# Two early loads, the second block of x and the K weights, issued from ScalarE's queue instead of SyncE's

**Profile.** How to read it: one execution, slowest core, us unless ns; L and a number is a source line. 1 busy time by engine, 2 the same in 40 slices (tenths; PEclk the granted TensorE clock), 3 DMA queues, 4 the chain that set the end, 5 groups by cost and what they waited for, 6 DMA issues and landing times.

```text
span 88.3 us, 1465 instructions; the slowest of 8 cores (86.5 to 88.3 us)
## 1 busy us (share of the span) xinstructions
PE 77.3 (88%) x521; PEld 59.2 (67%) x522; DVE 70.2 (80%) x164; ACT 52.4 (59%) x95; POOL 28.8 (33%) x44
## 2 busy tenths in 40 slices
PE   4994989999699998999999988999999999999200
PEld 1351979998479666673366356837999999999100
DVE  4546883899876999999999984779999999552980
ACT  5014752425999999999569555964992552263110
POOL 7920179500054699999960000000000000000040
PEclk9999999999999999999999999999999999999985
DMA  1889999999999999998000000000000000000003
GB/s 16 242 113 348 305 274 367 340 334 334 338 353 329 337 348 331 388 310 314 41 0 0 0 0 0 7 0 0 0 0 0 0 7 0 0 0 0 0 0 119
DMA packets 2598, 13.01 MB, mean 147 GB/s; under 512 B 288, under 2 KB 800, under 8 KB 1696
## 3 DMA queue, kind: packets, MB, share of 16 engines
q1 hardware_dynamic: 2448, 12.80, 45.1%
q10 hardware_dynamic: 144, 0.13, 0.4%
HBM read 12.66 MB, written 0.26 MB: 146 GB/s over the span
## 4 chain that ended last, share of the span: by engine, by line
issue 46%; PE 19%; DVE 17%; DMA 6%; POOL 4%; ACT 3%; POOLq 1%; SPq 1%; DVEq 0%
PE ps L773 6%; DMA x<-x 6%; DVE mx L626 4%; PE ps L866 4%; POOL gul L366 4%; PE ps L896 3%; PE ps L768 2%; DVE ms L635 2%; DVE rope_sum L586 2%; DVE kT L599 1%; PE ps L874 1%; DVE rope_sum L583 1%; POOLq L114 1%; PE ps L965 1%; ACT kT L412 1%
## 5 line engine op out<-in xcount | busy, mean ns | idle before, releaser
L366 POOL TENSOR_TENSOR gul<-gu_raw,guh 128x256 fp32r<-128x256 f32 x24 | 17.9, 779 | 9.8 <-ACT guh L405 7.5
L626 DVE TENSOR_REDUCE mx<-ps 128x1 f32<-128x512 f32 (+3 forms) x24 | 13.0, 594 | 1.5 <-PE ps L874 1.3
L369 POOL TENSOR_SCALAR away<-last_q,mv 128x256 f32<-128x256 int8 x1 | 1.1, 1082 | 38.9 <-DVE mv L545 38.9
L472 ACT ACTIVATE probs<-ps 128x384 f32<-128x384 f32 (+1 forms) x24 | 11.6, 534 | 2.6 <-PE ps L902 2.4
L896 PE MATMUL ps<-qT,kT 128*128 128x256 f32 (+2 forms) x32 | 10.9, 392 | 0.0
L866 PE MATMUL ps<-kT,qT 128*128 128x512 f32 (+2 forms) x24 | 9.0, 397 | 0.7 <-ACT qT L419 0.7
L816 PE MATMUL ps<-warm 128*128 128x512 bf16 x22 | 7.7, 504 | 1.4 <-POOL warm L329 1.3
L896 PEld LDWEIGHTS ps<-qT,kT 128*128 128x128 f32 x32 | 5.4, 190 | 3.4 <-ACT probs L472 2.5
L1006 PE MATMUL ps<-gul,x2h 128*128 128x384 f32 (+2 forms) x32 | 7.6, 319 | 0.0
L405 ACT ACTIVATE guh<-gu_raw 128x768 fp32r<-128x768 f32 x8 | 6.6, 841 | 0.0
L643 DVE TENSOR_TENSOR wdl<-wd_raw,wdh 128x1536 fp32r<-128x1536 f32 (+1 forms) x4 | 6.5, 1622 | 0.1
(11 more groups left out here) (122 smaller groups left out, 189.8 us busy)
## 6 DMA issues: line engine op xcount, KB each, us to landing
gu_raw<-gu SPq DMA_DIRECT2D x2, 1536.0 KB, 16.9
wd_raw<-wd SPq DMA_DIRECT2D x1, 2816.0 KB, 15.5
gu_raw<-gu SPq DMA_DIRECT2D x1, 1408.0 KB, 24.7
x<-x SPq DMA_DIRECT2D x4, 256.0 KB, 6.0
wq<-wq SPq DMA_DIRECT2D x1, 1024.0 KB, 9.7
wo_raw<-wo SPq DMA_DIRECT2D x1, 1024.0 KB, 21.4
gu_raw<-gu SPq DMA_DIRECT2D x1, 1024.0 KB, 27.5
wk<-wk SPq DMA_DIRECT2D x1, 256.0 KB, 6.3
```

The source lines that it names most:

```text
L366: ins = pool.tensor_tensor(lo[:, cols], raw[:, cols], hi[:, cols], ALU.subtract)
L472: act.activation(probs[half][:, 2 * pair + e, o:end], ps[:, S_BANK[n % len(S_BANK)], 0:end - o], ACT.Exp, scale=float(SCALE)).then_inc(exp ...
L626: dve.tensor_reduce(mx[j][:, qb, heads[0]:heads[-1] + 1], bank(max_bank(u))[:, 0:(qb + 1) * P * len(heads)].rearrange("p (e n) -> p e n", ...
```

**Timings so far.**

| what | before |
|---|---|
| time, median of 3 runs | 90.11 us |
| profiled execution, its own time | 90.3 us |
| its span, slowest core (all cores) | 88.3 us (86.5 to 88.3) |
| TensorE, VectorE, ScalarE, GpSimd busy | 88%, 80%, 59%, 33% |
| granted TensorE clock, mean of the slowest core | 0.983 |
| bytes on SyncE's queue (q1), on ScalarE's (q10) | 12.80 MB, 0.13 MB |

**Computes.**

```python
x = x + _layernorm(_L0_attn_ref(_layernorm(x), Wq, Wk, Wv, Wo))
x = x + _layernorm(_L0_ffn_ref(_layernorm(x), w_gate, w_up, w_down))
# attention: q, k, v = h @ Wq.T, h @ Wk.T, h @ Wv.T; rope on q and k;
#   probs = softmax(causal(q k^T / sqrt(16))); out = (probs @ v) @ Wo.T
# ffn: inter = silu(gate(h/128)) * up(h/128), rounded to int8;
#   out = down(inter), rounded to int8
```

**Change tried.** The loads of x block 1 and of wk leave SyncE's program and become the first two instructions of ScalarE's, ahead of the load of its table. The semaphores that they raise are the same.

```diff
         def _(sp):
             sp.dma_start(x[:, 0, :], x_in[0]).then_inc(x_loaded[0], 16)
             sp.dma_start(tab[:, T_EYE:T_END], tables[:, T_EYE:T_END]).then_inc(eye_loaded, 16)
-            sp.dma_start(x[:, 1, :], x_in[1]).then_inc(x_loaded[1], 16)
-            sp.dma_start(wk[:, :, :], wk_in).then_inc(wk_loaded, 16)
             sp.dma_start(x[:, 2, :], x_in[2]).then_inc(x_loaded[2], 16)
...
+            act.dma_start(x[:, 1, :], x_in[1]).then_inc(x_loaded[1], 16)
+            act.dma_start(wk[:, :, :], wk_in).then_inc(wk_loaded, 16)
             act.preload_act_table(ACT.Sqrt)
```

**Estimate beforehand.** The prediction took the arrival of x, not arithmetic, to bound the first 12 us. Of 1.25 us saved at block 1, 0.5 us remains: 90.11 - 0.5 = 89.6 us; it predicted 89.65 us, range 89.0 to 90.5 us.

**After the run.** Slower: a run takes 2.2% more time than it did.

| | before | after |
|---|---|---|
| median | 90.12 us (4 runs) | 92.27 us (4 runs, 91.52 to 93.48) |
| ratio of the times | | 1.0223, 95% interval 1.0157 to 1.0289 |
| profiled execution: time, span | 90.3 us, 88.3 us | 91.66 us, 89.6 us |
| spans of the eight cores | 86.5 to 88.3 us | 85.8 to 89.6 us |

The kernel became about 2.2% slower. The ratios compare undisturbed executions only: of the kernel before they leave out, among others, 10 of 27 executions in the later sessions, which took 91.4 to 92.3 us, each with a core whose mean granted clock was under 0.974, as all four executions of the changed kernel had.

A forecast was written before the change was run, and what follows sets the result against it.

The forecast's parts named there:

- Removing the wait for block 1: TensorE, block 1's transposes: they start at about 7.4 us, 1.25 us sooner, of which 0.5 us remains at block 2.
- block 2 would land as before: Block 2's transfer: the same bytes stand ahead of it, so its landing is unchanged and 11.17 - 10.66 = 0.5 us remains.
- 0.65 us of room: Q projection, starting at 14.34 us: wq lands at 13.7 us, so starting up to 0.65 us sooner is possible.
- The slower way: Blocks 0 and 1 share 16 DMA engines; block 0 lands about 1.5 us later, 0.4 us slack goes, time about 90.7 us.
- no bytes are added: DMA loads: the change moves two issues of about 0.43 us each to ScalarE's queue without adding bytes.
- ScalarE's table load: Start of ScalarE's program: it moves back some 0.9 us, ending near 2.9 us; first use is at 4.95 us, so free.

**Why the prediction was wrong.**

**The outcome and its main cause.** 89.65 us was predicted with a range of 89.0 to 90.5, and 92.27 us was measured, 1.0223 times before (1.0157 to 1.0289). The main cause is that block 0 of x, which everything waits for first, no longer had the DMA engines to itself: with block 1 and wk issued at 0.73 and 1.15 us on a second queue, VectorE could read block 0 only at 5.72 to 6.16 us on one core of each pair, where it had been 3.94 us at the latest. TensorE ran out of warm-up work at 5.3 to 6.0 us on these cores, waited 1.65 to 2.25 us, and on three of the four the granted clock then fell to 0.50, the 1.2 GHz level, so that the first K projection took 2.28 to 3.12 us instead of 1.95. The slowest core sets the time.

**Removing the wait for block 1 gives about half a microsecond: nearly the right size on half the cores, for a wrong reason.** The prediction took away TensorE's 1.25 us wait for block 1, kept 0.5 us of it, because block 2 would land as before, and passed that on to the end. Cores 0, 2, 5 and 7 gained 0.4 to 0.9 us: their spans are 85.8 to 86.2 us. But block 2 did not land as before: they read it 0.56 to 1.41 us sooner (7.29 for 8.70 us on core 2) and start its transposes 0.43 to 1.24 us sooner (9.23 for 10.47 us). Part of that was lost again at the Q projection, where the prediction saw 0.65 us of room; TensorE waited 0.63 us for wq on core 2 and 0.42 us on core 7. The first products of queries and keys start 0.36 to 0.83 us sooner than on the same cores before. That this is near 0.5 us is luck, and none of it counts, as these cores were not the slowest.

**The slower way was named, and under-priced.** The sentence on the strongest way to a slower end said that blocks 0 and 1 share the 16 DMA engines, that block 0 may land 1.5 us later and use up 0.4 us of slack, for 90.7 us; the predicted sum left it out, and so did the range, whose upper end was 90.5. This is the step that failed: with "no bytes are added" the sum took the landing of block 0 as unchanged. The lateness was 1.78 to 2.40 us on four cores (6.09 for 3.94 us on core 4 is 2.15), and 0.35 to 0.63 us on the others. On core 4 SyncE's queue moved 0.27 MB from 1 to 4 us where it had moved 0.54, and ScalarE's queue 0.21. With the loads held back to 3 us block 0 was read at 3.32 to 3.94 us on every core; with block 1 second in SyncE's own queue, at 3.39 to 3.75 us. With block 1 alone on ScalarE's queue it was read at 4.66 to 6.23 us on four cores, with wk alone there at 5.07 to 5.71 us on four. So what delays it is a load that starts together with it on another queue. Whether such a load would do harm from 0.4 us behind it, where the second load in SyncE's queue is issued, was not tried.

The Trainium skill has the rule, in "DMA: Bandwidth & Descriptors", section "Queues, rings and completion order": each DMA engine takes turns between the queues that have work, a packet at a time. By that rule a load at the head of a second queue takes turns with block 0 at once, and one behind block 0 in its own queue does not; for block 0 the runs agree: on the latest core it was read at 6.16 us with block 1 and wk on the second queue, and at 3.75 us with block 1 behind it in its own. They do not show even turns in general: with ScalarE's loads held back to 3 us its queue moved 2 packets at most on any core from 3 to 6 us, while SyncE's moved 261 to 365.

**The clock was not in the price at all.** It is the larger part of the loss. On core 4 the transposes of block 1 start only 0.25 us later than before (8.92 for 8.67 us), as block 1 was in. At the lower clock they and the warm-up product behind them take longer (0.95 for 0.66 us, 0.63 for 0.38 us), so that the first K projection starts 0.71 us later (10.09 for 9.38 us), and it takes 1.17 us longer (3.12 for 1.95 us). That is 1.88 us at the transposes of block 2 (13.05 for 11.17 us), 0.25 us of it from the landing and 1.63 us from the clock. Of the 1.88 us 1.44 us is left when the first products of queries and keys start (25.47 for 24.03 us), and the span is 1.3 us longer. The test is the changed kernel with 15 warm-up products instead of 11: block 0 was as late (6.05 us on core 4), but the K projection took 1.95 us, no core's mean clock was under 0.974 in ten executions, and the time was 90.58 us, 1.0027 times before (0.9993 to 1.006). So the fall of the clock is about 2.0 of the 2.2 per cent, some 1.8 us, with an uncertainty of about 0.7 per cent; what is left of the late landing is within it. The profiles say the same core by core. With the loads as changed, with the table load ahead of them, or with block 1 alone on ScalarE's queue, the six cores whose clock fell to 0.50 have spans of 89.1 to 89.7 us; the three that had block 0 at 5.7 us or later and kept 1.00 have 87.6 to 88.4 us.

The kernel before is not free of this either: in 10 of 27 executions, at 91.4 to 92.3 us, one or two of its cores had a mean clock under 0.974. The change made it the rule, in four executions of four. Where in those executions of before the clock fell is not known, as none of them was profiled.

The clock fell after 1.65 us of idle TensorE on core 4 (0.57 from 9 to 10 us, after 1.00), and it did not after 1.71 us on core 6, whose K projection took 1.95 us and started at 9.26 us for 9.19 before, and whose span is 87.6 us for 87.9 before. What makes the difference between these two cores was not settled.

**ScalarE's table load was judged right.** It moved from 0.73 to 1.64 us and nothing waited for it. With the table load put ahead of the two loads, these were issued at 0.77 and 1.18 us all the same, and block 0 was late on one core of each pair (5.81 to 6.54 us), at 91.54 us.

**What stays open.** Why one core of a pair and not both: in the changed kernel and in its variants with 15 warm-up products and with the table load first, each of the 12 pairs in the three profiles has exactly one core with block 0 at 4.9 us or later. With block 1 alone or wk alone on ScalarE's queue one core of each pair is the later one too; over these five profiles the two cores of a pair are 0.8 to 2.6 us apart, against 0.6 us at most in the kernel before, in the one with the loads held back and in the one with block 1 second in SyncE's queue. Which of the two it is changes from run to run. From 2 to 3 us the DMA engines of core 4 of the changed kernel moved less than its neighbour's (windows in us, busy time of PE, PEld, DVE, ACT and POOL, granted clock, DMA share, GB/s):

```profile
2.00:3.00 1.00, 1.00 (x4) 0.31 (x3) 0.98 (x1) 0.92 (x1) 1.00 (x2) 1.00 0.73 174
```

and on core 5:

```profile
2.00:3.00 1.00, 1.00 (x4) 0.31 (x3) 0.99 (x1) 0.92 (x1) 1.00 (x2) 1.00 0.93 285
```

From 3 to 4 us they moved 295 and 339 GB/s. The Trainium skill says in "HBM Reference", section "Specifications (TRN2)", that the two cores of a pair share one memory's bandwidth. That would make them rivals for it; the pattern agrees, but no run here took one core of a pair away, so this link is argued and not shown.

**What to carry to other kernels.**

A second DMA queue was no second path here: two loads issued on it at 0.73 and 1.15 us ran beside the one that everything waits for, and half the cores had that one 1.78 to 2.40 us late. Let such a load be alone in flight, or first in the one queue. To get a load sooner, move it forward within its queue: exchanging two lines gave 89.13 us where a second queue gave 92.27. On eight cores ask of every early load what the unluckiest core does when it lands 2 us late, and whether TensorE has work until then, for losing the clock cost more than the late landing (15 warm-up products for 11 brought 92.27 us back to 90.58).

**What the hardware showed that was not expected.**

- A small load on a second queue can wait long beside bulk in the first: 256 KB issued at 3.05 us on ScalarE's queue took 6.8 to 9.3 us, while the same block, issued on that queue at 0.73 us, took 3.3 to 5.6 us.
- A table load did not hold back the DMA issues behind it in ScalarE's program: the first was issued at 0.77 us, while the table load ran from 0.74 to 2.02 us.
- A little order is worth a lot at the head of a queue: with the 64 KB identity behind block 1 instead of ahead of it, block 1 was read at 4.80 instead of 7.18 us on core 4, although its issue moved by only 0.48 us (1.62 to 1.14). From 4 to 5 us the DMA engines of the kernel before moved only 27 to 86 GB/s on the eight cores; why was not settled.
